# A decoder in one kernel: experts' weights in rings of three, four chunks in flight, norms' last step and relus on ScalarE, a new order

### Which function is being tuned?

```python
def _layernorm(x, axis=-1, eps=1e-05):
    m = jnp.mean(x, axis=axis, keepdims=True)
    v = jnp.var(x, axis=axis, keepdims=True)
    return (x - m) / jnp.sqrt(v + eps)
...
        def _moe(x, Wr, br, W1, b1, W2, b2):
            B, S, D = x.shape
            E = Wr.shape[1]
            xt = x.reshape(-1, D)
            logits = xt @ Wr + br
            top_vals, top_idx = jax.lax.top_k(logits, TOP_K)
            mask = jnp.zeros_like(logits, dtype=bool).at[jnp.arange(xt.shape[0])[:, None], top_idx].set(True)
            sparse_logits = jnp.where(mask, logits, -jnp.inf)
            gate = jax.nn.softmax(sparse_logits, axis=-1)
            h = jax.nn.relu(jnp.einsum('td,edh->teh', xt, W1) + b1)
            y = jnp.einsum('teh,ehd->ted', h, W2) + b2
            out = jnp.einsum('ted,te->td', y, gate)
            return out.reshape(B, S, D)
```

### Which lines change?

The experts' weights no longer stay in memory: each expert layer has a ring of three places, and SyncE loads expert n + 3 into the place of expert n when the sums of expert n are done, for each chunk anew. XB and XT get four places rather than three. ScalarE takes the norm's last step (as an activation with scale and bias, for which GpSimd makes the negated mean and its product with the scale), except in the last cross attention, and it takes all relus. The order of turns is a new one. Cut to its core (calls that pass on S_AT for W_AT, and the same GpSimd steps in the cross attention, are left out):

```diff
-LIVE = 3
+LIVE = 4
+RING = 3
...
-    "00000000000000010000000001010001001100000101011101000001010101010101101202022002210212022102201210120102020212"
-    "01021200121201221210212012102110201102100101010201010000101210002020102000000000000000000001001111000201010200"
-    "20102001122112212233112333333323133232123231212232323311322313133212313121232222323232311212321323113221232132"
-    "32323231232132132323132131311111111111311113311123131333112131331211112131123322323222323222232322323223223233"
-    "2323333323233233223232322332323333333333333333333333333333333333"
+    "00000000000000010010101010010101110010101010101021210220101211021012021002220120010212010120212103233301110230"
+    "20301313013302132132002002113120131033130032010213012021131030132020103231102023110011203012013202212021112321"
+    "10321320210313202132023211223201012023211312121301023131213210231230230300320031010200303102032030203230020032"
+    "33302230332020230330232322212201210331011313100313110101313131012312113121332313133332331223212221221122322132"
+    "1221321221223221132333323233322332323323233332332332333333333333"
...
+EXPERTS = ("L0_ffn_W1", "L0_ffn_W2", "L1_ffn_W1", "L1_ffn_W2")
+KEPT_GROUPS = [g for g, cols in enumerate(W_COLS) if cols[0][0] not in EXPERTS]
+S_AT, _at = {}, 0
+for _g in KEPT_GROUPS:
+    for _n, _w in W_COLS[_g]:
+        S_AT[_n] = (_at, _w)
+        _at += _w
+S_TOTAL = _at
...
-        WS = sb("WS", [P, W_TOTAL])
-        W = lambda n: WS[:, W_AT[n][0]:W_AT[n][0] + W_AT[n][1]]
+        WS = sb("WS", [P, S_TOTAL])
+        W = lambda n: WS[:, S_AT[n][0]:S_AT[n][0] + S_AT[n][1]]
+        WE = [sb("WE0", [P, RING, 2, 512]), sb("WE1", [P, RING, 2, 256])]
...
+        def load_group(sp, g):
+
+            a, b = GROUP_AT[g], GROUP_AT[g + 1]
+            at = S_AT[W_COLS[g][0][0]][0]
+            sp.dma_start(WS[:, at:at + b - a], weights[:, a:b]).then_inc(w_loaded[g], 16)
+
+        def load_expert(sp, m, n):
+
+            for j in range(2):
+                a, w = W_AT[EXPERTS[2 * m + j]]
+                a, w = a + n % 8 * (w // 8), w // 8
+                sp.dma_start(WE[m][:, n % RING, j], weights[:, a:a + w]).then_inc(expert_loaded[m][n % RING], 16)
...
-                for g in range(1, len(W_COLS)):
-                    a, b = GROUP_AT[g], GROUP_AT[g + 1]
-                    sp.dma_start(WS[:, a:b], weights[:, a:b]).then_inc(w_loaded[g], 16)
+                for e in range(RING):
+                    load_expert(sp, 0, e)
+                load_group(sp, 3)
+                for e in range(RING):
+                    load_expert(sp, 1, e)
+                load_group(sp, 5)
+                load_group(sp, 6)
...
+        def norm_shift(pool, i, name):
+
+            pool.eng.wait_ge(*pool.own())
+            G.tensor_tensor(shift[:, tiles_of(i)], mean[:, tiles_of(i)], rstd[:, tiles_of(i)], ALU.mult)\
+                .then_inc(pool.flag(name + ".offset"), 1)
+
+        def norm_mean(pool, i, name):
+
+            pool.eng.wait_ge(sig(name + ".var"), i + 1)
+            G.tensor_scalar(mean[:, tiles_of(i)], mv[:, tiles_of(i), 0], -1.0, None, ALU.mult).then_inc(pool.step(), 1)
...
-        def end_norm_dve(dve, L, i):
-            norm_apply(dve, i, R[:, i], xc(i), L, L + ".x")
+        def end_norm_act(act, L, i):
+
+            act.eng.wait_ge(sig(L + ".offset"), i + 1)
+            for t in range(4):
+                k = 4 * i + t
+                ins = A.activation(xc(i)[:, t], R[:, i, t], ACT.Identity, bias=shift[:, k:k + 1], scale=rstd[:, k:k + 1])
+                if t == 3:
+                    ins.then_inc(act.flag(L + ".x"), 1)
+                else:
+                    ins.then_inc(act.step(), 1)
...
         def end_slots_act(act, L, i):
             yield
+            end_norm_act(act, L, i)
             end_act(act, L, i)
             yield
 
         def end_slots_dve(dve, L, i, product=None, base=None):
             end_sum_dve(dve, L, i, product, base)
             yield
-            end_norm_dve(dve, L, i)
             yield
 
         def end_slots_pool(pool, L, i):
+            norm_mean(pool, i, L)
             norm_rstd(pool, i, L)
+            norm_shift(pool, i, L)
...
             def hidden_pe(self, pe, i, e):
+                n = 8 * i + e
+                pe.wait_ge(expert_loaded[self.m][n % RING], 32 * (n // RING + 1))
                 for j in range(self.J):
                     v = psum.take(pe, f"{self.L}.h{i}.{e}.{j}")
-                    PE.matmul(v, self.W1[:, e, j], XT[:, slot(i)], start=True, stop=True)\
+                    PE.matmul(v, self.W[:, n % RING, 0, j], XT[:, slot(i)], start=True, stop=True)\
                         .then_inc(psum.filled(f"{self.L}.h{i}.{e}.{j}"), 1)
...
-                        ins = PE.matmul(v[:, tile(t)], self.HT[:, e % 2, j, tile(t)], self.W2[:, e, j],
+                        ins = PE.matmul(v[:, tile(t)], self.HT[:, e % 2, j, tile(t)], self.W[:, (8 * i + e) % RING, 1, j],
                                         start=j == 0, stop=j == self.J - 1)
                 ins.then_inc(psum.filled(f"{L}.y{i}.{e}"), 1)
 
+            def sp(self, sp, i):
+                yield
+                yield
+                for e in range(8):
+                    n = 8 * i + e + RING
+                    if n < 8 * CHUNKS:
+                        sp.wait_ge(*psum.made(f"{self.L}.y{i}.{e}"))
+                        load_expert(sp, self.m, n)
+                    yield
+                yield
+
...
-                return j % 4 != 3
+                return True
...
-            for j in range(0, 4, 2):
+            for j in range(4):
...
-            for j in (1, 3):
-                dve.eng.wait_ge(*psum.made(f"cos.h2{i}.{j}"))
-                V.tensor_scalar(cos.H2[:, j], psum.view(f"cos.h2{i}.{j}"), bcol("L1_attn_b2", j), 0.0,
-                                ALU.add, ALU.max).then_inc(dve.read(f"cos.h2{i}.{j}"), 1)
...
+                live = {}
+                for i, stage in ORDER:
+                    if stage in ("moe0", "moe1"):
+                        if (i, stage) not in live:
+                            live[i, stage] = {"moe0": moe0, "moe1": moe1}[stage][i].sp(sp, i)
+                        next(live[i, stage], None)
```

More of the change, by code:

```diff
@@ L117 @@
 GROUP_AT.append(_at)
-W_TOTAL = _at
+EXPERTS = ("L0_ffn_W1", "L0_ffn_W2", "L1_ffn_W1", "L1_ffn_W2")
[6 more added lines that the diff above has]
+S_TOTAL = _at
 B_COLS = [("L0_xattn_bq", 1), ("L0_xattn_bk", 1), ("L0_ffn_b1", 32), ("L1_attn_b1", 1), ("L1_attn_b2", 4),
@@ L240, in decoder @@
         w_loaded = [sem(f"w_loaded{g}") for g in range(len(W_COLS))]
+        expert_loaded = [[sem(f"expert_loaded{m}{k}") for k in range(RING)] for m in range(2)]
         small_loaded, consts_made, x_stored = sem("small_loaded"), sem("consts_made"), sem("x_stored")
@@ L298, in decoder @@
         rstd = sb("rstd", [P, 16])
+        shift = sb("shift", [P, 16])
+        mean = sb("mean", [P, 16])
         ARENA = (nc.sbuf_bytes_remaining - 64) // 4
@@ L336, in _ @@
                 sp.dma_start(XALL[:, 0:4], x[:, 0:4]).then_inc(x_loaded[0], 16)
-                sp.dma_start(WS[:, GROUP_AT[0]:GROUP_AT[1]], weights[:, GROUP_AT[0]:GROUP_AT[1]]).then_inc(w_loaded[0], 16)
+                load_group(sp, 0)
                 sp.dma_start(BC[:], bcols).then_inc(small_loaded, 16)
@@ L582, in ret_pe @@
                 PE.matmul(v, W(w), x_t, start=True, stop=True).then_inc(psum.filled(f"ret.{n}{i}"), 1)
-            w0 = W_AT["L0_attn_Wv"][0]
+            w0 = S_AT["L0_attn_Wv"][0]
             for half in range(2):
@@ L1055, in pool @@
                 yield from idle(6)
+                if not self.last:
+                    norm_mean(pool, i, L)
                 norm_rstd(pool, i, L)
+                if not self.last:
+                    norm_shift(pool, i, L)
                 yield
@@ L1067, in decoder, with __init__ @@
         class Moe:
-            def __init__(self, i, L, prefix, before, group1, group2, J, b2, top2):
-                self.L, self.p, self.before, self.g1, self.g2, self.J, self.b2, self.top2 = \
-                    L, prefix, before, group1, group2, J, b2, top2
+            def __init__(self, i, L, prefix, before, J, b2, top2):
+                self.L, self.p, self.before, self.J, self.b2, self.top2 = L, prefix, before, J, b2, top2
                 a = Carve(i, L)
@@ L1077, in __init__ @@
                 self.GT = a(T, parts=8)
-                self.W1 = W(prefix + "_W1").rearrange("p (e j h) -> p e j h", e=8, j=J)
-                self.W2 = W(prefix + "_W2").rearrange("p (e j d) -> p e j d", e=8, j=J)
+                self.m = b2
+                self.W = WE[b2].rearrange("p r w (j x) -> p r w j x", j=J)
             def pe(self, pe, i):
@@ L1090, in pe @@
                 pe.wait_ge(small_loaded, 48)
-                pe.wait_ge(w_loaded[self.g1], 16)
                 self.hidden_pe(pe, i, 0)
@@ L1097, in pe @@
                 ins.then_inc(psum.filled(f"{L}.gT{i}"), 1)
```

(9 more changed lines are left out.)

### Where does the old version spend its time?

One profiled execution on the slowest core, in us unless ns is written; L12 is line 12 of the kernel. 1 busy time (PEld: TensorE's weight loads), 2 busy tenths in 40 slices (PEclk: granted clock), 3 DMA queues, 4 the chain that ended last, 5 costly groups with the idle time before them and its releaser, 6 DMA issues.

```text
span 1568.6 us, 26271 instructions
## 1 busy us (share of the span) xinstructions
PE 1227.6 (78%) x10240; PEld 858.2 (55%) x10240; DVE 1095.4 (70%) x2717; ACT 542.3 (35%) x989; POOL 150.0 (10%) x163
## 2 busy tenths in 40 slices
PE   3589789898989889866888978889786765778851
PEld 2357556666666566644565756566554434556530
DVE  3443566578855777688979976777678788577747
ACT  1132333343332554431323343553343330345410
POOL 3200211101011000202010021000100001100011
PEclk9589889898999999985989988999988887889985
DMA  8000000000000000000000000000000000000000
GB/s 319 37 1 1 1 1 1 1 1 1 1 1 1 1 2 1 1 1 1 1 1 1 1 1 1 2 2 1 1 1 1 1 1 1 1 1 2 2 1 27
DMA packets 5136, 16.61 MB, mean 11 GB/s; under 512 B 2568, under 2 KB 2712, under 8 KB 4376
## 3 DMA queue, kind: packets, MB, share of 16 engines
q1 hardware_dynamic: 5016, 14.94, 2.4%
HBM read 13.89 MB, written 1.05 MB: 10 GB/s over the span
## 4 chain that ended last, share of the span: by engine, by line
PE 57%; DVE 23%; issue 9%; ACT 7%; POOL 2%; DVEq 0%; ACTq 0%; POOLq 0%
PE banks L1127 10%; PE banks L1111 9%; PE banks L1870 4%; PE banks L1858 4%; PE banks L1874 3%; DVE arena L1675 3%; DVE arena L1674 3%; DVE XALL L464 2%; PE banks L866 2%; ACT arena L928 2%; DVE st L447 2%; DVE arena L1983 2%; PE banks L880 2%; PE banks L1853 1%; PE banks L1883 1%
## 5 line engine op out<-in xcount | busy, mean ns | idle before, releaser
L1127 PEld LDWEIGHTS banks<-WS,arena 128*128 128x128 f32 x1536 | 181.9, 193 | 32.2 <-issue 31.2
L1127 PE MATMUL banks<-WS,arena 128*128 128x128 f32 x1536 | 184.1, 277 | 7.4 <-DVE arena L1169 7.4
L1111 PE MATMUL banks<-XT,WS 128*128 128x512 f32 x384 | 181.5, 609 | 0.0
L1160 ACT ACTIVATE arena<-banks,BC 128x512 f32<-128x512 f32 x160 | 108.4, 687 | 174.9 <-PE banks L1111 174.7
L1983 DVE RECIPROCAL arena<-banks 128x256 f32<-128x256 f32 x64 | 112.5, 1757 | 78.6 <-PE banks L1874 78.5
L457 POOL TENSOR_TENSOR rstd<-var,minus_half 128x4 f32<-128x4 f32 x56 | 57.2, 1021 | 1147.6 <-DVE var L452 1147.6
L1969 DVE TENSOR_REDUCE arena<-banks 128x4 f32<-128x1024 f32 x128 | 150.6, 1218 | 23.0 <-PE banks L1835 21.4
L1950 ACT ACTIVATE arena<-banks 128x1024 f32<-128x1024 f32 x128 | 124.8, 1021 | 96.8 <-PE banks L1858 96.8
L524 ACT COPY arena<-banks 128x512 f32<-128x512 f32 x108 | 61.5, 588 | 197.7 <-PE banks L519 53.6
L1200 DVE SCALAR_TENSOR_TENSOR R<-banks,arena,R 128x128 f32<-128x128 f32 x256 | 72.1, 344 | 76.6 <-PE banks L1127 74.8
L1111 PEld LDWEIGHTS banks<-XT,WS 128*128 128x128 f32 x384 | 70.4, 196 | 68.7 <-issue 68.2
(11 more groups left out here) (299 smaller groups left out, 2192.3 us busy)
## 6 DMA issues: line engine op xcount, KB each, us to landing
WS<-in_weights SPq DMA_DIRECT2D x3, 2048.0 KB, 16.7
WS<-in_weights SPq DMA_DIRECT2D x1, 2368.0 KB, 27.3
RW<-in_rows SPq DMA_DIRECT2D x1, 1032.0 KB
XALL<-in_x SPq DMA_DIRECT2D x4, 256.0 KB, 18.0
out_dram<-arena SPq DMA_DIRECT2D x4, 256.0 KB, 2.3
WS<-in_weights SPq DMA_DIRECT2D x1, 900.0 KB, 18.4
WS<-in_weights SPq DMA_DIRECT2D x1, 645.0 KB, 21.5
WS<-in_weights SPq DMA_DIRECT2D x1, 580.0 KB, 4.7
```

The lines of the kernel that those rows point to most:

```text
L1111: PE.matmul(v, self.W1[:, e, j], XT[:, slot(i)], start=True, stop=True)\
L1127: ins = PE.matmul(v[:, tile(t)], self.HT[:, e % 2, j, tile(t)], self.W2[:, e, j], start=j == 0, stop=j == self.J - 1)
L1160: A.activation(self.HT[:, e % 2, j], psum.view(f"{self.L}.h{i}.{e}.{j}"), ACT.Relu, bias=bcol(self.p + "_b1", e * self.J + j))\
```

### How long did it take before?

| what | before |
|---|---|
| time, median of 3 runs | 1569.95 us (1566.36 to 1571.66) |
| the profiled execution: its time, its span | 1570.36 us, 1568.6 us |
| TensorE matmuls busy | 1227.6 us, 78% |
| TensorE weight loads busy | 858.2 us, 55% |
| VectorE busy | 1095.4 us, 70% |
| ScalarE busy | 542.3 us, 35% |
| GpSimd busy | 150.0 us, 10% |
| granted TensorE clock, mean | 0.888 |
| moved by DMA | 16.61 MB |

### What did the forecast say?

TensorE, busy 1227.6 of 1568.6 us, was taken to set the time for most of the span. The terms summed as 1570 - 16 - 40 - 40 + 19, about 1490 us, with a range of 1435 to 1550 us.

### Did it help?

The edit saved 7.0% of the run time.

The changed kernel takes 1461.85 us (median of 4 runs, 1453.9 to 1465.22) against 1570.81 us (median of 4 runs, 1566.36 to 1574.99): the ratio is 0.9299, with a 95% interval of 0.9253 to 0.9346. The profiled execution has a span of 1463.5 us and a mean granted clock of 0.912, against 1568.6 us and 0.888.

What follows compares the result with a forecast made beforehand.

Steps and rivals of the forecast that it cites:

- VectorE's relief: Norms' last step (about 46 us) and experts' relus (23.8 us) leave VectorE for ScalarE; forecast to bring about 16 us.
- Exposed latency of the norm by way of GpSimd and ScalarE: Two small added GpSimd steps in each norm, mean and shift; forecast to cost 0.4 us on 40 norms, 16 us.
- The wait for the norms: TensorE's 76.6 us wait ahead of the transposes; a fourth chunk gives it other work, forecast to take 40 us back.
- The shorter solo end with what lies ahead of it: Last chunk alone for 12 turns rather than 34, its long attention stage overlapping other chunks; forecast to bring 40 us.
- TensorE's own work: TensorE's busy 1227.6 us; only its other 341 us were named as the stock the change can draw on.
- Loads of experts: Streaming 24 MB of experts' weights rather than 6 MB, issued one expert's turn ahead, mostly hidden; forecast to cost 3 us.
- The way to the other side: ScalarE waits for norms' shifts, relus and copies queue behind, TensorE waits for it and expert loads; about 1590 us, slower 0.13.

### Why was the prediction right in its range and wrong in its terms?

The time, 1461.85 us, lies within the range of 1435 to 1550 us, 28 us below the 1490 forecast. But the sum was made of terms that were taken one by one, and that step failed: the terms are not additive. The main cause of the 109 us is that the new order and the norms' last step on ScalarE fit each other. With the rings alone (old order, norms and relus on VectorE) the kernel took 1572.43 us; with the rings and the norms and relus on ScalarE, under the old order, 1611.91 us; with the rings and the new order, the norms and relus on VectorE, 1586.72 us. Each half alone loses (39.5 and 14.3 us against the rings alone), both together gain 110.6 us. With nothing but the norms' last step put back on VectorE the changed kernel took 1580.28 us, 118 us more.

The mechanism: an engine here does its work strictly in its order. With the new order and its four chunks in flight, TensorE stands less for the rest taken together: its waits for results of VectorE and ScalarE other than the norms sum to 225.3 us in the kernel before, 170.4 with the norms put back on VectorE and 164.2 in the changed kernel. But VectorE then has much work of other chunks between a norm's statistics and its last step; that step waited a mean of 8.81 us after its inputs were there, and TensorE stood for 123.7 us ahead of the transposes, 76.6 in the kernel before. On ScalarE it waited 3.67 us, and TensorE stood for 62.1 us. The granted clock differs too: the same 10240 matmuls took 1243.2 us at a mean granted clock of 0.880 with the norms put back, and 1196.8 us at 0.912 in the changed kernel; no run separates the clock from the waits. The Trainium skill, page "TensorE: Matmul & The Clock Gate", section "Architectural detail: the array is 16× 32×32, not 1× 128×128", says "ACT/DVE are strict FIFO". The trace agrees: a last step whose scale was ready at 1346.45 us began at 1361.93 us, behind other chunks' work.

Term by term:

- VectorE's relief, forecast as 16 us by its 23% share of the chain: wrong in kind. VectorE was busy for 70% of the span before and after. Relus put back on VectorE (28.1 us of its busy time) changed the time by 4.5 us, and the intervals of the two ratios overlap; norms put back (41.2 us) changed it by 118 us. What counts here is whose wait the moved work ends, not how much was moved.
- Exposed latency of the norm by way of GpSimd and ScalarE, forecast as 0.4 us on 40 norms, 16 us: mis-sized, and worked out from no row, as the kernel before has no such steps. Under the old order the first norm takes 3.56 us from the start of the variance to the transposes rather than 2.47, so 1.09 us more. In the means over 40 norms GpSimd's two added steps are 0.58 us and the longer last step (1.65 rather than 1.17 us) 0.48 us, while the queue ahead of the step became 0.50 us shorter. TensorE's wait for the norms grew by 31.6 us, and the kernel lost 39.5 us, with the relus moved too. The two sides of the move were there to be seen: it lengthens the norm's chain and shortens its queue, and the order decides which counts more.
- The wait for the norms, of which 40 of 76.6 us were to come back by the fourth chunk: 14.5 us did (62.1 us remain). By the order alone, with VectorE as before, it grew to 125.3 us.
- The shorter solo end with what lies ahead of it, 40 us: right in kind, too large for the end alone. With a solo end of 34 turns again the changed kernel took 1480.94 us, so the end is worth 19 us, with the norms on ScalarE. The two terms of the order together were to bring 80 us; the order with norms and relus on VectorE cost 14.3 us. Not named at all was the middle: from 150 to 650 us TensorE's idle time fell from 58.5 to 18.6 us, though from 650 to 1150 us it rose by 18.5 us.
- TensorE's own work, taken as fixed, with its idle time as all there was to draw on: the span fell by 105.1 us, and 30.8 of them are the same 10240 matmuls done in less time, at a granted clock of 0.912 rather than 0.888.
- Loads of experts, 3 us: 4.8 us between the medians (1572.43 and 1567.60 us), a ratio of 1.0005 to 1.0040; right. A 256 KB load landed in 2.9 us, and no wait of TensorE ended with one.
- The way to the other side, ScalarE standing for shifts while TensorE waits, for 1590 us: something like it happened under the old order (1611.91 us): ScalarE stood for shifts for 80.3 us, and TensorE's wait for the norms rose from 78.0 to 109.6 us. But the relus and copies that were to queue behind hardly showed: TensorE's waits for ScalarE's other results went from 80.0 to 83.9 us, and none was for a load. Under the new order ScalarE stood for shifts for 48.9 us, and TensorE's wait for the norms stayed below that of before.

That the total came within 28 us of the forecast is luck: errors offset each other. Added up, what the rings, the order and ScalarE's work each did alone would give 1626 us; the measured 1461.85 us rests on the fit of the last two, which no term of the forecast stood for.

### What carries over to other kernels?

Where engines work in a fixed order, the price of a step on an engine is its own length plus what stands ahead of it there; read it as the time from its last input to its start, and move the steps that another engine waits for to the engine whose queue is short at that moment. An order and an assignment of work to engines belong together: judge them in pairs, since here either alone lost where both together gained. A ring for weights that streams 24 MB rather than holding 6 MB cost less than half a per cent here, where the DMA engines were nearly idle before.

### What did the hardware show that was not expected?

The norm's last step on a 128 x 128 tile takes a median of 340 ns on VectorE in the kernel before and of 482 ns on ScalarE in the changed one, both with two per-partition operands (lines of one source line: duration min/median/max, first and last start):

```profile
L464 DVE TENSOR_SCALAR XALL<-R,mv,rstd x176: 332/340/1359, 61.8 to 1533.1; 128x128 f32<-128x128 f32 x176
```
```profile
L528 ACT ACTIVATE XALL<-R,shift,rstd x160: 477/482/546, 66.2 to 1396.5; 128x128 f32<-128x128 f32 x160
```

The Trainium skill, page "ScalarE: Activation LUTs", section "What ACT_TABLE_LOAD costs", gives 186 ns plus 0.833 ns per column, and about 93 ns for each pointer operand; an estimate from it for two such operands and 128 columns is 479 ns. The trace agrees. With the relu of 128 x 512, with one such operand, it is the other way: a mean of 688 ns on ScalarE in the changed kernel, 744 ns on VectorE before. So the length of a moved instruction is to be read for its own width.

The transposes, which stand behind the norms' wait, became faster one by one: the median transposing matmul took 417 ns in the kernel before and 273 ns in the changed one, with the same minimum of 272 ns. Before:

```profile
L490 PE MATMUL banks<-ident,XALL x160: 272/417/476, 62.9 to 1504.9; 128*128 128x128 f32 x160
```

and after:

```profile
L538 PE MATMUL banks<-ident,XALL x160: 272/273/477, 67.9 to 1397.7; 128*128 128x128 f32 x160
```

The median is 273 ns in the three kernels that have both the new order and the norms on ScalarE, at mean granted clocks of 0.907 to 0.916, and 417 to 421 ns in the other five, at 0.874 to 0.889. What makes the difference was not tried apart.
